# Depthwise 7x7 convolution as banded products over four shifted copies of x, with the group norm applied to its output

**Trace summary.** The page is one execution under the profiler, slowest core; times in us unless marked ns, Lnnn a source line. Parts: engine busy times, 40 slices in busy tenths (PEclk is TensorE's granted clock), DMA queues, the critical chain, the costliest instruction groups (busy, mean ns, idle before and its releaser), DMA issues. The chain is left out here.

```text
span 1250.6 us, 21287 instructions
## 1 busy us (share of the span) xinstructions
PE 1037.1 (83%) x6617; PEld 839.5 (67%) x6618; DVE 800.4 (64%) x1968; ACT 645.5 (52%) x1468; POOL 276.9 (22%) x291
## 2 busy tenths in 40 slices
PE   4999599999554638999998069999999965999998
PEld 4998388778443538888787056766666643787785
DVE  5000856666866667444443578787878865798997
ACT  4000234434343320544454378686877764888886
POOL 5000760000331016777776321000000000000000
PEclk9999799999785765999999569999999977999999
DMA  9000330000000020111112510000000003744740
GB/s 252 9 1 15 129 117 3 0 0 1 0 1 1 1 67 3 50 51 52 50 50 47 136 70 2 2 0 0 0 0 0 0 1 73 131 87 101 114 87 18
DMA packets 35901, 53.86 MB, mean 43 GB/s; under 512 B 4322, under 2 KB 22130, under 8 KB 35208
## 3 DMA queue, kind: packets, MB, share of 16 engines
q1 hardware_dynamic: 31240, 43.75, 15.0%
q0 software_dynamic: 4608, 9.45, 2.7%
HBM read 44.14 MB, written 9.04 MB: 43 GB/s over the span
## 5 line engine op out<-in xcount | busy, mean ns | idle before, releaser
L1947 DVE TENSOR_REDUCE f_neg_max<-psum 128x1 f32<-128x128 f32 (+7 forms) x128 | 95.6, 752 | 16.5 <-PE psum L1875 15.3
L304 PE MATMUL psum<-conv_xn,conv_taps 128*128 128x128 f32 x448 | 103.7, 395 | 1.9 <-DVE conv_xn L269 1.9
L304 PEld LDWEIGHTS psum<-conv_xn,conv_taps 128*128 128x128 f32 x448 | 103.5, 326 | 2.0 <-DVE conv_xn L269 2.0
L938 PE MATMUL psum<-ident,y 128*128 128x128 f32 x128 | 33.0, 408 | 85.1 <-ACT y L898 84.3
L1649 ACT ACTIVATE e_hid<-psum,f_b 128x512 f32<-128x512 f32 x128 | 87.7, 691 | 30.4 <-PE psum L88 28.6
L2003 ACT ACTIVATE f_prob<-psum,f_neg_max 128x128 f32<-128x128 f32 (+7 forms) x128 | 95.2, 745 | 12.9 <-DVE f_neg_max L1947 11.1
L1889 PE MATMUL psum<-ident,f_prob 128*128 128x128 f32 x576 | 89.9, 284 | 12.0 <-ACT f_prob L2003 9.8
L1717 DVE TENSOR_TENSOR e_weighted<-e_hid,e_gate_all 128x512 f32<-128x512 f32 x128 | 87.5, 684 | 11.1 <-DMA e_gate_all<-gate_rows 11.1
L1449 DVE TENSOR_TENSOR e_hid<-e_gate,psum 128x342 f32<-128x342 f32 x72 | 36.8, 511 | 80.3 <-ACT e_gate L1403 78.7
L938 PEld LDWEIGHTS psum<-ident,y 128*128 128x128 f32 x128 | 21.7, 205 | 96.8 <-ACT y L898 96.3
L1310 POOL DMA_INDIRECT y_rows<-e_y_out,e_scatter_to x72 | 71.2, 989 | 28.6 <-issue 19.8
(11 more groups left out here) (381 smaller groups left out, 2798.0 us busy)
## 6 DMA issues: line engine op xcount, KB each, us to landing
e_gate_all<-gate_rows SPq DMA_DIRECT2D x16, 1024.0 KB, 12.0
conv_taps<-in_taps SPq DMA_DIRECT2D x16, 224.0 KB, 6.5
b_stage<-in_w SPq DMA_DIRECT2D x4, 684.0 KB, 4.7
conv_x<-in_x_conv SPq DMA_DIRECT2D x2, 1024.0 KB, 6.1
resid<-in_x_tok SPq DMA_DIRECT2D x1, 2048.0 KB, 10.6
x_rows<-y SPq DMA_DIRECT2D x1, 2048.0 KB, 8.7
e_xT_hi<-y_rows SPq DMA_DIRECT2D x4, 512.0 KB, 7.0
e_xT_lo<-y_rows SPq DMA_DIRECT2D x4, 512.0 KB, 7.3
```

The lines of the kernel that those rows point to most:

```text
L304: t.matmul(ps[:, c // 4, c % 4 * P:c % 4 * P + P], taps[:, c, :, d], xn[:, :, c, d:d + H], start=(d == 0), stop=(d == TAPS - 1))
L938: mm = t.transpose(ps[:, m, b * P:b * P + P], xh[:, m * B + b], k.ident[:])
L1947: v.tensor_reduce(neg_max[:, n:n + 1], sc(n), AX.X, ALU.max, negate=True).then_inc(max_ready, 1)
```

**Timings so far.**

| what | before |
|---|---|
| median of 3 runs | 1253.13 us (1252.84 to 1254.82) |
| span of the profiled execution (its core, first to last instruction) | 1250.6 us |
| TensorE busy over the span | 1037.1 us (83%) |
| VectorE / ScalarE / GpSimd busy | 800.4 / 645.5 / 276.9 us |
| TensorE, line 304 (the convolution) | 103.7 us in 448 instructions |
| GpSimd and ScalarE zeroing the weights | 12.1 and 12.2 us |

**Reference program.**

```python
def _L0_conv_ref(x, dw_kernel, bn_gamma, bn_beta, bn_mean, bn_var, wq, wk, wv, wo, attn_scale):
    y = conv_general_dilated(x, kern, padding='SAME', feature_group_count=c)   # depthwise, 7x7
    y = relu(y)
    y = (y - bn_mean) * (bn_gamma / sqrt(bn_var + 1e-5)) + bn_beta
    q, k, v = y @ wq, relu(y @ wk), y @ wv
    return (softmax(q @ k.T * attn_scale) @ v) @ wo
...
def _gn(v, G=32, eps=1e-05):      # mean and variance of 4 channels x 32 x 32 pixels of one image
    ...
x = x + _L0_conv_ref(_gn(x), ...)      # x is (4, 32, 32, 128), float32
x = x + _L1_conv_ref(_gn(x), ...)
t = x as tokens
t = t + _L2_attn_ref(_ln_t(t), ...); t = t + _L2_ffn_ref(_ln_t(t), ...)
t = t + _L3_attn_ref(_ln_t(t), ...); t = t + _L3_ffn_ref(_ln_t(t), ...)
```

**Patch.** x is no longer normalized before the convolution. Four copies of x, each shifted by one row more, are laid out in device memory with padding rows between the images and loaded in 8 chunks, so that the 128 contraction rows are 4 row offsets by 32 columns. Two products accumulate rows 0 to 3 and 4 to 6 of the kernel. Each is done for 4 channels in turn, with 32 columns of weights, to 4 blocks of PSUM partitions. The banded weights come ready from device memory. Statistics are still taken from a separate copy of x, and the norm is applied behind the convolution: `reach` holds for each channel and pixel the sum of the taps that fall inside the image, and the output is (y - mean * reach) / deviation. Relu and batch norm follow. VectorE does this for batch 0, GpSimd for batches 1 to 3, ahead of its weight splitting; `reach` and its product stand in the space of the later weights `w2`, whose load waits for that.

```diff
-PADDED = H + TAPS - 1
+PITCH = 3 + B * (H + 3) + 1
...
+    k.reach = flat2(k.w2)[:, 0:N].rearrange("p (h w) -> p h w", h=H)
+    k.reach_off = flat2(k.w2)[:, N:2 * N]
...
-    PARTS, EACH = 4, 8
+    CHUNKS = 8
+    EACH = 32 // CHUNKS
+    STATS_AT = 2
+    xs = k.sb("conv_xs", [P, 32, 4, PITCH], ctx=ctx)
+    taps = k.sb("conv_taps", [P, 32, 4, 2, 32], ctx=ctx)
...
-            for i in range(2):
-                some = slice(i * B // 2, i * B // 2 + B // 2)
-                sp.dma_start(xc[:, some], a["x_conv"][:, some]).then_inc(x_loaded[i], 16)
-            length = a["taps"].shape[1]
-            for i in range(PARTS):
-                sp.wait_ge(taps_zeroed[i], 1)
-                for r in range(4):
-                    windows = bass.AP(a["taps"].tensor, (32 * r + EACH * i) * length,
-                                      [[TAPS, 32], [length, EACH], [1, W * TAPS]])
-                    band = taps[32 * r:32 * r + 32, EACH * i:EACH * i + EACH, 32 * r:32 * r + 32]
-                    sp.dma_start(band.rearrange("p c w d -> p c (w d)"), windows).then_inc(taps_loaded[i], 16)
-            sp.dma_start(bn[:], a["bn"]).then_inc(bn_loaded, 16)
+            for i in range(CHUNKS):
+                some = slice(i * EACH, i * EACH + EACH)
+                sp.dma_start(xs[:, some], a["x_rows4"][:, some]).then_inc(chunk_loaded[i], 16)
+                sp.dma_start(taps[:, some], a["taps"][:, some]).then_inc(chunk_loaded[i], 16)
+                if i == 0:
+                    sp.dma_start(dw[:], a["dw"]).then_inc(dw_loaded, 16)
+                    sp.dma_start(bn, a["bn"]).then_inc(bn_loaded, 16)
+                if i == STATS_AT:
+                    sp.dma_start(xc[:], a["x_conv"]).then_inc(x_loaded, 16)
...
+            dve.wait_ge(dw_loaded, 16)
+            for i, some in enumerate(inside):
+                v.tensor_reduce(by_w[:, :, i], dw[:, :, some], AX.X, ALU.add).then_inc(reach, 1)
+            dve.wait_ge(reach, 7)
+            for i, some in enumerate(inside):
+                v.tensor_reduce(by_hw[:, i], by_w[:, some].rearrange("p h w -> p w h"), AX.X, ALU.add).then_inc(reach, 1)
+            dve.wait_ge(reach, 14)
+            v.tensor_copy(by_h[:, :, 0:3], by_hw[:, :, 0:3]).then_inc(reach, 1)
+            v.tensor_copy(by_h[:, :, 3:W - 3], by_hw[:, :, 3:4].to_broadcast([P, TAPS, W - 6])).then_inc(reach, 1)
+            v.tensor_copy(by_h[:, :, W - 3:W], by_hw[:, :, 4:7]).then_inc(reach, 1)
+            dve.wait_ge(reach, 17)
+            v.tensor_copy(k.reach[:, 0:3], by_h[:, 0:3]).then_inc(reach, 1)
+            v.tensor_copy(k.reach[:, 3:H - 3], by_h[:, 3:4].to_broadcast([P, H - 6, W])).then_inc(reach, 1)
+            v.tensor_copy(k.reach[:, H - 3:H], by_h[:, 4:7]).then_inc(reach, 1)
+            dve.wait_ge(own_made, 2)
+            v.tensor_reduce(own_group[:], own4[:].rearrange("p r g -> p g r"), AX.X, ALU.max).then_inc(reach, 1)
+
+            dve.wait_ge(x_loaded, 16)
+            for q in range(32):
+                v.bn_stats(parts[:, q], x_groups[:, q]).then_inc(counted, 1)
...
+            mine = own_group[:].unsqueeze(1).to_broadcast([P, B, 8])
+            by_b = lambda t: t[:].rearrange("p (b g) -> p b g", b=B)
+            dve.wait_ge(reach, 21)
+            v.tensor_tensor(by_b(masked), by_b(mean), mine, ALU.mult).then_inc(chain, 1)
+            dve.wait_ge(chain, 5)
+            v.tensor_reduce(k.neg_mean, by_b(masked), AX.X, ALU.add).then_inc(chain, 1)
...
-            for g in range(8):
-                for b in range(B):
-                    q = b * 8 + g
-                    v.tensor_scalar(xn[:, b, 4 * g:4 * g + 4, 3:3 + H], xc[:, b, 4 * g:4 * g + 4], mean[:, q:q + 1],
-                                    inv[:, q:q + 1], ALU.subtract, ALU.mult).then_inc(normed, 1)
+            v.tensor_tensor(by_b(masked_inv), by_b(inv), mine, ALU.mult).then_inc(inverted, 1)
+            dve.wait_ge(inverted, 2)
+            v.tensor_reduce(k.inv_std, by_b(masked_inv), AX.X, ALU.add).then_inc(inverted, 1)
...
-            pe.wait_ge(zeroed, 8)
-            pe.wait_ge(agreed, 32)
-            t.matmul(ps[:, 0, 0:32], k.group_mean[:], mv[:, :, 0], start=True, stop=True).then_inc(averaged, 1)
-            pe.wait_ge(chain, 4)
-            t.matmul(ps[:, 1, 0:32], k.group_mean[:], spread[:], start=True, stop=True).then_inc(averaged, 1)
-            for c in range(32):
-                if c % 4 == 0:
-                    pe.wait_ge(normed, c + 4)
-                if c % EACH == 0:
-                    pe.wait_ge(taps_loaded[c // EACH], 64)
-                for d in range(TAPS):
-                    t.matmul(ps[:, c // 4, c % 4 * P:c % 4 * P + P], taps[:, c, :, d], xn[:, :, c, d:d + H],
-                                    start=(d == 0), stop=(d == TAPS - 1))
+
+            def average():
+
+                pe.wait_ge(zeroed, 6)
+                pe.wait_ge(agreed, 32)
+                t.matmul(MEAN, k.group_mean[:], mv[:, :, 0], start=True, stop=True).then_inc(averaged, 1)
+                pe.wait_ge(chain, 4)
+                t.matmul(VAR, k.group_mean[:], spread[:], start=True, stop=True).then_inc(averaged, 1)
+                pe.wait_ge(rooted, 1)
+
+            def convolve(c):
+                for part in range(2):
+                    x = xs[:, c, :, 4 * part:4 * part + B * (H + 3)].rearrange("p j (b h) -> p j b h", b=B)
+                    for j in range(4):
+                        t.matmul(ps[32 * j:32 * j + 32, c // 4, c % 4 * P:c % 4 * P + P], taps[:, c, j, part],
+                                 x[:, j, :, 0:H], start=(part == 0), stop=(part == 1))
+
+            for i in range(CHUNKS):
+                if i == CHUNKS - 1:
+                    average()
+                pe.wait_ge(chunk_loaded[i], 32)
+                for c in range(i * EACH, i * EACH + EACH):
+                    convolve(c)
...
+                sp.wait_ge(rest_chain, 4 * B - 4)
+                sp.wait_ge(first_chain, 1)
...
+                g = nc.gpsimd
+                for b in range(1, B):
+                    yb = y[:, b * N:(b + 1) * N]
+                    if b > 1:
+                        pool.wait_ge(rest_chain, 4 * b - 6)
+                    g.tensor_scalar(off, k.reach.rearrange("p h w -> p (h w)"), k.neg_mean[:, b:b + 1], None,
+                                    ALU.mult).then_inc(rest_chain, 1)
+                    pool.wait_ge(rest_chain, 4 * b - 3)
+                    pool.wait_ge(turned, b + 1)
+                    g.tensor_tensor(yb, yb, off, ALU.add).then_inc(rest_chain, 1)
+                    pool.wait_ge(rest_chain, 4 * b - 2)
+                    g.tensor_scalar(yb, yb, k.inv_std[:, b:b + 1], 0.0, ALU.mult, ALU.max).then_inc(rest_chain, 1)
+                    pool.wait_ge(rest_chain, 4 * b - 1)
+                    g.tensor_scalar(yb, yb, bn_s[:, 0:1], bn_s[:, 1:2], ALU.mult, ALU.add).then_inc(rest_chain, 1)
                 weights.split_loaded(pool, nc.gpsimd)
...
-                for b in range(B):
-                    yb = y[:, b * N:(b + 1) * N]
-                    dve.wait_ge(turned, b + 1)
-                    v.tensor_scalar(yb, yb, 0.0, bn[:, 2:3], ALU.max, ALU.subtract).then_inc(shifted, 1)
-                    dve.wait_ge(shifted, b + 1)
-                    v.tensor_scalar(yb, yb, bn_s[:, 0:1], bn[:, 1:2], ALU.mult, ALU.add).then_inc(y_done, 1)
+                yb = y[:, 0:N]
+                dve.wait_ge(turned, 1)
+                v.scalar_tensor_tensor(yb, k.reach.rearrange("p h w -> p (h w)"), k.neg_mean[:, 0:1], yb, ALU.mult,
+                                       ALU.add).then_inc(first_chain, 1)
+                dve.wait_ge(first_chain, 1)
+                v.tensor_scalar(yb, yb, k.inv_std[:, 0:1], 0.0, ALU.mult, ALU.max).then_inc(first_chain, 1)
+                dve.wait_ge(first_chain, 2)
+                v.tensor_scalar(yb, yb, bn_s[:, 0:1], bn_s[:, 1:2], ALU.mult, ALU.add).then_inc(first_chain, 1)
                 dve.wait_ge(k.resid_loaded, 16)
...
-    taps = np.zeros((C, 2 * W, TAPS), f)
-    taps[:, W - 4:W + 3] = np.transpose(L0_conv_dw_kernel[:, ::-1, :, 0], (2, 1, 0))
+    dw = L0_conv_dw_kernel[:, :, :, 0]
+    taps = np.zeros((8, W, W, C), f)
+    for kw in range(TAPS):
+        at = np.arange(max(0, 3 - kw), min(W, W + 3 - kw))
+        taps[:TAPS, at + kw - 3, at] = dw[:, kw][:, None]
+    rows = np.zeros((W, C, PITCH + 3), f)
+    rows[:, :, 3:3 + B * (H + 3)].reshape(W, C, B, H + 3)[..., :H] = np.transpose(x, (2, 3, 0, 1))
+    rows4 = np.stack([rows[:, :, s:s + PITCH] for s in range(4)])
```

More of the change, by code:

```diff
@@ L55, in __init__ @@
         self.same_channel = self.sb("same_channel", [P, P])
-        self.bn, self.bn_s = self.sb("bn", [P, 4]), self.sb("bn_s", [P, 2])
+        bn_all = self.sb("bn_all", [P, 6 + 2 * B])
+        self.bn, self.bn_s, self.neg_mean, self.inv_std = (
+            bn_all[:, 0:4], bn_all[:, 4:6], bn_all[:, 6:6 + B], bn_all[:, 6 + B:6 + 2 * B])
         self.norms = self.splits = 0
@@ L88, in product, with place_early_weights @@
```

(79 more changed lines are left out.)

**Outcome.** The kernel now needs 6.6% less time.

The kernel after takes 1171.83 us (median of 4 runs, 1169.82 to 1171.95) against 1253.97 us before (4 runs, 1252.84 to 1254.93): a ratio of 0.9342, 95% interval 0.9329 to 0.9356, 82.1 us less.

The account below looks back on a forecast made before the run. TensorE was taken to bound the old convolution, transfers the new one. Sum: 1253 - 77 (convolution) + 1 (extra pass) - 5 (VectorE freed) + 3 (clock) = 1175 us, range 1163 to 1200.

Parts of the forecast that it names:

- TensorE is the bound, at 228 ns for each of 448 products: In the old convolution, TensorE is busy throughout, 228 ns for each of 448 128x128 products; the stage ends near 122 us.
- the forecast's way to slower: In the new convolution, 32-column products do not overlap and run at half clock: 117 us, kernel about 1262 us; slower: chance 0.03.
- The new products, 256 at 43 ns, take 11 us, perhaps 20, and will not be the bound: In the new convolution, 256 products with 32 weight columns take TensorE 11 us, perhaps 20 with loads; transfers bound instead.
- 15.7 MB at 410 GB/s, so the stage ends near 45 us, and the statistics hide in that: New convolution's transfers take 38 us after a 3 us start; it ends near 45 us instead of 122, 77 us saved.
- Behind it 1 us more for a pass and 5 us less since VectorE is free, a net gain of 4 us: Behind the convolution, another batch 0 pass costs 1 us; VectorE skipping batches 1 to 3 before the projections saves 5 us.
- GpSimd's weight splitting starts 25 us later and has slack: Behind the convolution, GpSimd's twelve passes delay its weight splitting by some 25 us, which has slack.
- 3 us back through a clock that stays low longer: After the convolution, where TensorE mostly waits, the granted clock, 0.70 before, may stay low longer: 3 us back.

**Why the prediction was right.**

The kernel went from 1253.97 to 1171.83 us, where 1175 us, between 1163 and 1200, had been forecast.

**Main cause.** TensorE was the bound of the convolution, with 228 ns per instruction, and no longer is; its transfers are. The transposes behind it begin at 44.57 us instead of 122.29, 77.7 us earlier, nearly all of the 80.4 us by which the span shrank. 51.9 of them can be had without fewer or narrower products, by the weights' addresses: the kernel before took each column of weights 28 B behind the last, and with neighbouring addresses as its only change (and so the wrong taps), the same 448 instructions ended at 70.42 us and the kernel took 1203.4 us. What narrower products would bring at the old addresses wasn't run. The other 25.8 us come from the rest of the change together: the products start at 7.5 us instead of 18.3, where the kernel before's first product waited for the norm, and 64 instructions to the four blocks of partitions in turn take 1.96 us. With the same products block by block they took 5.9 us, the stage ended 11.8 us later and the kernel took 1181.0 us.

On the addresses: the Trainium skill, page "SBUF — State Buffer", section "Door 1: The DMA port swizzle", says that SBUF has 16-byte lines and that an access which crosses to a new line pays for it. By that rule each of the old columns pays. The trace agrees in kind: 326 ns for the median weight load at a step of 28 B, 188 ns at 4 B.

**TensorE is the bound, at 228 ns for each of 448 products.** The bound is right, the count is not: a float32 product shows as two instructions, so there were 224 products at 456 ns. It did no harm to the old side, as count and time per instruction were read in the same unit. It did harm to the forecast's way to slower, which took 456 ns as the price of a product at half the clock: that is what a 128x128 product already cost at the full one.

**The new products, 256 at 43 ns, take 11 us, perhaps 20, and will not be the bound.** Right in what matters, by some luck in the number. They are 256 products in 512 instructions, in 8 chunks of 64; at 43 ns each those would be 22 us. A chunk took 1.96 us, or 31 ns per instruction, at the full granted clock (2.4 GHz), and 3.64 us when it came after the 8.3 us pause and the granted clock was 0.50 (1.2 GHz); all eight together took 19.7 us. The first chunk also took 3.64 us, though its row shows a granted clock of 1.00; no run tells why. The slowest still took less than the 4.05 us between arrivals.

**15.7 MB at 410 GB/s, so the stage ends near 45 us, and the statistics hide in that.** Right: it ended at 44.6 us. That the transfers set it is shown by the run that loaded the banded weights for one chunk only: 3.67 MB less, no product less, the stage 7.8 us shorter, the kernel 1163.9 us. The statistics hid only just. Their averages are taken on TensorE ahead of the last chunk, and in the kernel after that chunk waited for its transfer, at 42.30 us. In two runs that left the convolution as it is, and changed only the passes or the places of tiles behind it, the last chunk waited for the statistics, until 43.4 and 43.3 us: the chunk before had taken 3.6 and 3.2 us at a granted clock of 0.53 and 0.59, and the transposes began 1.1 and 1.0 us later.

**Behind it 1 us more for a pass and 5 us less since VectorE is free, a net gain of 4 us.** Undersized: it was 6.4 us from the transposes to the first scores, 17.2 us instead of 23.6. The extra pass cost nothing: the first projection came 8.9 us behind the transposes instead of 9.6, as the three passes over batch 0 took 1.82, 1.49 and 0.81 us, where the second of the old two took 3.43 us beside a subtraction of GpSimd's weight splitting. The other 5.7 us were saved behind the first projection. The prediction priced only VectorE's passes, not the contention. GpSimd's weight splitting, which used to stretch them, now waits until its own passes are through. With all passes back on VectorE, and the splitting beside them again, the interval became 36.6 us and the kernel took 1192.7 us: passes that take 0.83 us at their shortest took up to 4.80 us beside a subtraction on GpSimd. How much of it is the passes and how much the contention, that run doesn't separate. The Trainium skill, page "SBUF — State Buffer", section "SBUF: two separate sides", says that VectorE, in some kinds of instruction, and GpSimd share a pair of ports, which the one that starts first holds for its whole instruction while the other waits. The trace agrees in kind: the pass of 4.80 us began 0.5 us after GpSimd's subtraction of 3.48 us and ended behind it.

**GpSimd's weight splitting starts 25 us later and has slack.** Right: it began 32 us behind the transposes instead of 4, 28 us later, and was through at 126 us, while the layer that needs the first of these weights began at 230 us.

**3 us back through a clock that stays low longer.** This step failed. The granted clock from the transposes to the first scores was 0.71 after and 0.73 before, and 1.00 and 0.99 in the attention behind it: nothing was given back there. What was given back, 3.7 us, lay elsewhere and stood in no term of the sum: the change also swapped the places of the tile `w_qk` and three small ones, which moved `w_qk` by 608 B per partition, and the last layer, which keeps its hidden values there, went from 217.1 to 219.8 us. With the four tiles in their old order it took 217.0 us and the kernel 1168.6 us. So the 3 us that the clock did not cost and the 3.7 us that nobody had priced nearly cancelled, and that the forecast came so close is in part luck.

**What to carry to other kernels.**

Before a convolution or a product is rebuilt, compare its time per instruction with another line of the same shape in the same trace: here one ran at 228 ns and one at 122, and nearly all of the difference was the step between weight columns, worth 50 us of the kernel. To have them, the weights must be laid out for it, as the run that changed the addresses alone multiplied by the wrong taps. Once TensorE is cheap, count the bytes that the new layout must load: their time is the new stage. When passes move between VectorE and GpSimd, ask what else GpSimd will start earlier or later, as the two slow each other.

**What the runs showed of the hardware that was not expected.**

- A step of 28 B between weight columns takes a float32 128x128 weight load from 188 to 326 ns, and a stream of products from 31.00 / 280 = 111 ns to 31.00 / 136 = 228 ns per instruction.
- Products with 32 columns of weights to four blocks of PSUM partitions in turn take 31 ns per instruction, to one block eight times in a row 92 ns: a factor of 3, by order alone. Whether the change of block counts, or that two products onto the same place no longer follow each other directly, stays open.
- The order of four tiles in memory, with no instruction changed, is worth 2.8 us in a stage of 217 us in which TensorE is busy for 199 us. The largest of them, which TensorE reads in that stage, lies 608 B further on in the faster order. The mechanism stays open.
